# Output stages of a two-layer tower: the softmax denominators inverted once per row in a 128x256 tile and read back with repeated rows

**Trace summary.** The page is one execution under the profiler, slowest core; times in us unless marked ns, Lnnn a source line. Parts: engine busy times, 40 slices in busy tenths (PEclk is TensorE's granted clock), DMA queues, the critical chain, the costliest instruction groups (busy, mean ns, idle before and its releaser), DMA issues.

```text
span 2859.9 us, 46541 instructions
## 1 busy us (share of the span) xinstructions
PE 2104.1 (74%) x11683; PEld 1204.8 (42%) x11683; DVE 1851.5 (65%) x3813; ACT 1135.4 (40%) x1936; POOL 1253.5 (44%) x1404
## 2 busy tenths in 40 slices
PE   2659957489777699999996529926499999236773
PEld 1447734367534323333331329923144444135652
DVE  3935463645455588888885724438688888668782
ACT  1325533235533145555554114512155544314551
POOL 5300020300111278888886562444355555537144
PEclk9879979789888699999998559968699999657885
DMA  3555320745302611112112323313322222512332
GB/s 81 204 153 117 87 63 13 274 110 123 97 15 93 219 38 41 41 42 50 41 41 85 134 68 95 92 35 144 118 56 57 61 61 55 129 40 88 102 114 70
DMA packets 224369, 253.57 MB, mean 89 GB/s; under 512 B 31644, under 2 KB 157629, under 8 KB 223740
## 3 DMA queue, kind: packets, MB, share of 16 engines
q1 hardware_dynamic: 215004, 232.95, 28.6%
q0 software_dynamic: 9216, 18.89, 2.5%
HBM read 128.58 MB, written 122.33 MB: 88 GB/s over the span
## 4 chain that ended last, share of the span: by engine, by line
PE 46%; DVE 18%; issue 11%; POOL 8%; DMA 6%; ACT 4%; SPq 3%; DVEq 2%; POOLq 1%; ACTq 1%; PEldq 0%
PE bank L1171 7%; PE bank L1165 6%; PE bank L1101 6%; PE bank L1137 5%; PE bank L1157 3%; PE bank L1884 3%; DMA work<-work 2%; POOL rows_scr L1742 2%; DVE work L1292 2%; DVE work L467 2%; PE bank L1482 2%; POOL work L659 2%; PE bank L1489 2%; SPq L950 2%; POOL work L1751 2%
## 5 line engine op out<-in xcount | busy, mean ns | idle before, releaser
L1233 ACT ACTIVATE work<-bank 128x1024 f32<-128x1024 f32 (+2 forms) x704 | 522.4, 742 | 599.9 <-PE bank L1137 319.5
L1292 DVE TENSOR_REDUCE work<-bank 128x1 f32<-128x512 f32 (+1 forms) x896 | 537.7, 628 | 132.0 <-PE bank L1101 83.3
L921 POOL TENSOR_TENSOR r_work<-work 128x1024 fp32r<-128x1024 f32 (+4 forms) x256 | 431.5, 1689 | 81.3 <-ACT work L1233 80.7
L1101 PE MATMUL bank<-work 96*128 96x512 bf16 (+1 forms) x896 | 334.8, 377 | 52.0 <-DMA work<-v_scr 44.9
L1171 PE MATMUL bank<-r_work,vr_all 128*64 128x512 f32 (+1 forms) x896 | 297.2, 401 | 0.4 <-POOL r_work L921 0.4
L1165 PE MATMUL bank<-work 128*64 128x512 bf16 (+1 forms) x896 | 276.6, 378 | 27.7 <-ACT work L1246 22.7
L921 DVE TENSOR_TENSOR r_work<-work 128x1024 fp32r<-128x1024 f32 (+3 forms) x256 | 271.1, 1059 | 23.0 <-ACT work L1233 21.5
L1137 PE MATMUL bank<-work 99*128 99x512 bf16 (+1 forms) x896 | 269.6, 362 | 0.5 <-ACT work L1233 0.5
L1289 DVE TENSOR_REDUCE work<-bank 96x4 f32<-96x512 f32 x192 | 131.7, 687 | 151.1 <-PE bank L1096 145.5
L1751 POOL DMA_INDIRECT work<-made_scr,work x128 | 127.7, 998 | 226.2 <-DMA made_scr<-work 158.1
L659 POOL TENSOR_TENSOR work<-work 128x352 bf16<-128x352 f32 (+2 forms) x80 | 90.5, 1131 | 265.5 <-DVE work L786 265.5
(11 more groups left out here) (261 smaller groups left out, 4258.5 us busy)
## 6 DMA issues: line engine op xcount, KB each, us to landing
z_scr<-work SPq DMA_DIRECT2D x384, 64.0 KB, 2.0
work<-z_scr SPq DMA_DIRECT2D x96, 256.0 KB, 4.0
work<-k_stack SPq DMA_DIRECT2D x32, 444.0 KB
work<-q_stack SPq DMA_DIRECT2D x32, 432.0 KB
work<-rows_scr SPq DMA_DIRECT2D x108, 128.0 KB, 2.5
made_scr<-work SPq DMA_DIRECT2D x108, 128.0 KB
work<-q_stack SPq DMA_DIRECT2D x64, 192.0 KB
work<-k_stack SPq DMA_DIRECT2D x64, 192.0 KB
```

The lines of the kernel that those rows point to most:

```text
L921: eng.tensor_tensor(R["rest"][t % 4][:, lo:T], R["p"][t % 4][:, lo:T], R["high"][t % 4][:, lo:T], ALU.subtract).then_inc(S[name], 1)
L1101: last = pe.matmul(o[:, 0:w], R["q"][0:sr, j, t * P:(t + 1) * P], R["k"][0:sr, j, k0:k0 + w], start=True, stop=True)
L1233: act.activation(o, x, ACT.Exp, scale=SCALE).then_inc(S["exp"], 1)
L1292: ins = v.tensor_reduce(R["mh"][:, j % 4, t, k0 // CH:k0 // CH + 1], o[:, 0:w], AX_X, ALU.max)
```

**Old kernel.**

| what | value |
|---|---|
| median of three runs | 2867.99 us |
| the profiled execution's own time | 2861.67 us |
| its span | 2859.9 us |
| TensorE / VectorE busy | 2104.1 us (74%) / 1851.5 us (65%) |
| ScalarE / GpSimd busy | 1135.4 us (40%) / 1253.5 us (44%) |
| mean granted TensorE clock | 0.855 |
| window output phase of the first layer | 362.8 to 394.0 us of the span |
| full output phase | 1553.0 to 1599.1 us |
| causal output phase | 2456.7 to 2503.9 us |

**Task.**

```python
a = jax.nn.softmax(scores, axis=-1)
out = jnp.einsum('bhtw,btwhd->bthd', a, vg).reshape(B, Tt, E)   # window, two layers
x = x + (out @ Wo + bo)
...
z = jnp.einsum('bhqk,bhkc->bhqc', attn, v).transpose(0, 2, 1, 3).reshape(b, l, c)   # full
z = z @ w_end + b_end
...
att = jnp.where(causal, att, -jnp.inf)
att = jax.nn.softmax(att, axis=-1)
out = jnp.einsum('bgpij,bjgh->bgpih', att, v)
return jnp.transpose(out, (0, 2, 1, 3, 4)).reshape(b, t, c)   # causal
```

**Change tried.** The denominators' first copies (one row of 1024 per head) are read from z_scr[3] into one tile of 128 x 256. VectorE's reciprocal inverts it in place; two copies of the result are written to r_scr in memory, and each chunk reads its inverses from there, each row repeated for eight partitions (r_scr holds each row twice, which makes sixteen). ScalarE and GpSimd do nothing in the output phases any more; the sum of the first two numerator parts moves to VectorE, and the second product and the Newton factor are gone. SyncE issues the loads of the denominators, then the numerator loads of four chunks, then waits for the reciprocal.

```diff
--- before.py
+++ after.py
@@ -177,6 +177,7 @@
         k_ones = scratch("k_ones", (3, 1184), BF16)
         v_scr = scratch("v_scr", (B, H, P, 12 * HD))
         z_scr = [scratch(f"z_scr{x}", (U, HD, T)) for x in range(4)]
+        r_scr = scratch("r_scr", (U, 2, T))
         rows_scr = [scratch(f"rows_scr{x}", (tiles_in_half(E1) * SLOTS_IN_TILE, P)) for x in range(HALVES)]
         made_scr = [scratch(f"made_scr{x}", (tiles_in_half(E1) * SLOTS_IN_TILE, P)) for x in range(HALVES)]
 
@@ -1364,26 +1365,46 @@
         ou_n = take([OR, CH])
         ou_n1 = take([OR, CH])
         ou_n2 = take([OR, CH])
-        ou_d = take([OR, CH])
+        ou_r = take([OR, CH])
         ou_z = take([OR, CH])
-        ou_r = take([OR, CH])
-        ou_t = take([OR, CH])
-        OU_NAMES = ["n1", "n2", "log", "rec", "dr", "newton", "raw", "z", "mm", "x"]
-        OU_DMA = ["in0", "in1", "in2", "in3"]
+        ou_c = take([U * T // P])
+        OU_NAMES = ["rec", "n1", "n2", "z", "mm", "x"]
+        OU_DMA = ["sums", "back", "in0", "in1", "in2", "in3", "inv0", "inv1", "inv2", "inv3"]
 
         def out_in(S, l, c, parts):
 
             uses = NCH // OR
-            before = 2 * uses * (LAYERS if parts else l) + (4 * uses * (l - LAYERS) if parts else 0)
-            return S[f"in{c % OR}"], at(before + (4 if parts else 2) * (c // OR + 1), 16)
+            before = uses * l + (2 * uses * (l - LAYERS) if parts else 0)
+            return S[f"in{c % OR}"], at(before + (3 if parts else 1) * (c // OR + 1), 16)
+
+        def out_inverse(S, l, c):
+            return S[f"inv{c % OR}"], at(NCH // OR * l + c // OR + 1, 16)
+
+        def out_sums(l, scramble, parts):
+
+            if scramble:
+                sums = scrambled(z_scr[3]).rearrange("(b x y m) s h r -> x y h b (m s) r", x=2, y=2, m=2)
+                back = r_scr.rearrange("u e t -> (u e t)").rearrange("(n e x c) -> e x n c", n=U * 2, e=2, x=2)
+                into = [(ou_c[64 * x:64 * (x + 1), y * P:(y + 1) * P], sums[x, y, 0, :, :, :])
+                        for x in range(2) for y in range(2)]
+                return into, [(back[e, x], ou_c[64 * x:64 * (x + 1), :]) for e in range(2) for x in range(2)]
+            if parts:
+                sums = z_scr[3].rearrange("u d (q t) -> d u q t", q=4)[0, :, :, :]
+                back = r_scr.rearrange("u e (q t) -> e u q t", q=4)
+            else:
+                sums = z_scr[3].rearrange("u d (q t) -> d u q t", q=4)[0, :, :, :]
+                back = r_scr.rearrange("u e (q t) -> e u q t", q=4)
+            return [(ou_c, sums)], [(back[e], ou_c) for e in range(2)]
 
         def out_sp(sp, S, l, scramble=False, parts=True):
-            for c in range(NCH):
+            sums, back = out_sums(l, scramble, parts)
+
+            def rows_in(c):
                 b, g, s = c // 2, c % 2, S[f"in{c % OR}"]
                 if c >= OR:
                     sp.wait_ge(S["z"], at(l * NCH + c + 1 - OR))
-                for buf, src in ((ou_d, z_scr[3]), (ou_n, z_scr[0]), (ou_n1, z_scr[1]), (ou_n2, z_scr[2]))[
-                        0:4 if parts else 2]:
+                for buf, part in ((ou_n, 0), (ou_n1, 1), (ou_n2, 2))[0:3 if parts else 1]:
+                    src = z_scr[part]
                     if scramble:
 
                         rows = scrambled(src).rearrange("u s h r -> u (s h) r").rearrange(
@@ -1394,51 +1415,51 @@
                         sp.dma_start(buf[:, c % OR, :], src[b * H:(b + 1) * H, :, g * CH:(g + 1) * CH].rearrange(
                             "u d t -> (u d) t")).then_inc(s, 16)
 
-        def out_act(act, S, l, parts=True):
-
-            settled(act)
-            act.preload_act_table_set("natural_log_exp_and_others")
-            for c in range(NCH):
+            def inverse_in(c):
+                b, g = c // 2, c % 2
+                if scramble:
+                    rows = r_scr.rearrange("u e t -> (u e t)").rearrange("(b m n c) -> b m n c", b=B, m=2, c=CH
+                                                                         )[b, g].unsqueeze(1).broadcast_to([2 * H, H, CH])
+                else:
+                    rows = r_scr.rearrange("u e t -> (u e) t")[b * 2 * H:(b + 1) * 2 * H, g * CH:(g + 1) * CH
+                                                               ].unsqueeze(1).broadcast_to([2 * H, H, CH])
+                sp.dma_start(ou_r[:, c % OR, :], rows).then_inc(S[f"inv{c % OR}"], 16)
+
+            for dst, src in sums:
+                sp.dma_start(dst, src).then_inc(S["sums"], 16)
+            for c in range(OR):
+                rows_in(c)
+            sp.wait_ge(S["rec"], at(l + 1))
+            for dst, src in back:
+                sp.dma_start(dst, src).then_inc(S["back"], 16)
+            sp.wait_ge(S["back"], at(2 * l + len(back), 16))
+            for c in range(OR):
+                inverse_in(c)
+            for c in range(OR, NCH):
+                rows_in(c)
+                inverse_in(c)
+
+        def out_dve(v, S, l, bias, project=True, parts=True):
+            def first_two(c):
                 n, g = l * NCH + c, c % OR
-                act.wait_ge(*out_in(S, l, c, parts))
-                if c >= OR:
-                    act.wait_ge(S["z"], at(n + 1 - OR))
-                act.activation(ou_r[:, g, :], ou_d[:, g, :], ACT.Ln).then_inc(S["log"], 1)
-                act.wait_ge(S["log"], at(n + 1))
-                act.activation(ou_r[:, g, :], ou_r[:, g, :], ACT.Exp, scale=-1.0).then_inc(S["rec"], 1)
-
-        def out_pool(pool, S, l, parts=True):
-            for c in range(NCH):
+                v.wait_ge(*out_in(S, l, c, parts))
+                v.tensor_tensor(ou_n[:, g, :], ou_n[:, g, :], ou_n1[:, g, :], ALU.add).then_inc(S["n1"], 1)
+
+            def third(c):
+                n, g = l * NCH + c, c % OR
+                v.wait_ge(S["n1"], at(n + 1 - LAYERS * NCH))
+                v.tensor_tensor(ou_n[:, g, :], ou_n[:, g, :], ou_n2[:, g, :], ALU.add).then_inc(S["n2"], 1)
+
+            def z(c):
                 n, g = l * NCH + c, c % OR
                 if parts:
-                    pool.wait_ge(*out_in(S, l, c, parts))
-                    pool.tensor_tensor(ou_n[:, g, :], ou_n[:, g, :], ou_n1[:, g, :], ALU.add).then_inc(S["n1"], 1)
-                pool.wait_ge(S["rec"], at(n + 1))
-                if c >= OR:
-                    pool.wait_ge(S["z"], at(n + 1 - OR))
-                pool.tensor_tensor(ou_t[:, g, :], ou_d[:, g, :], ou_r[:, g, :], ALU.mult).then_inc(S["dr"], 1)
-                pool.wait_ge(S["dr"], at(n + 1))
-                settled(pool)
-                pool.tensor_scalar(ou_t[:, g, :], ou_t[:, g, :], -1.0, 2.0, ALU.mult, ALU.add
-                                   ).then_inc(S["newton"], 1)
-
-        def out_dve(v, S, l, bias, project=True, parts=True):
-            def raw(c):
-                n, g = l * NCH + c, c % OR
-                if parts:
-                    v.wait_ge(S["n1"], at(n + 1 - LAYERS * NCH))
-                    v.tensor_tensor(ou_n[:, g, :], ou_n[:, g, :], ou_n2[:, g, :], ALU.add).then_inc(S["n2"], 1)
                     v.wait_ge(S["n2"], at(n + 1 - LAYERS * NCH))
-                v.wait_ge(S["rec"], at(n + 1))
+                else:
+                    v.wait_ge(*out_in(S, l, c, parts))
+                v.wait_ge(*out_inverse(S, l, c))
                 if c >= OR:
                     v.wait_ge(S["mm"], at(n + 1 - OR))
-                v.tensor_tensor(ou_z[:, g, :], ou_n[:, g, :], ou_r[:, g, :], ALU.mult).then_inc(S["raw"], 1)
-
-            def z(c):
-                n, g = l * NCH + c, c % OR
-                v.wait_ge(S["raw"], at(n + 1))
-                v.wait_ge(S["newton"], at(n + 1))
-                v.tensor_tensor(ou_z[:, g, :], ou_z[:, g, :], ou_t[:, g, :], ALU.mult).then_inc(S["z"], 1)
+                v.tensor_tensor(ou_z[:, g, :], ou_n[:, g, :], ou_r[:, g, :], ALU.mult).then_inc(S["z"], 1)
 
             def add(c):
                 n, g = l * NCH + c, c % OR
```

More of the change, by code:

```diff
@@ L1452, in add @@
                     v.tensor_tensor(x, x, ou_z[:, g, :], ALU.add).then_inc(S["mm"], 1)
-            for c in range(NCH + 3):
-                if c >= 3:
-                    add(c - 3)
+            v.wait_ge(S["sums"], at(l + (4 if not project else 1), 16))
+            settled(v)
+            v.reciprocal(ou_c, ou_c).then_inc(S["rec"], 1)
+            for c in range(NCH + 2):
+                if parts and c < NCH:
+                    first_two(c)
+                if c >= 2:
+                    add(c - 2)
+                if parts and c < NCH:
+                    third(c)
                 if c < NCH:
-                    raw(c)
-                if 1 <= c <= NCH:
-                    z(c - 1)
+                    z(c)
         def out_pe(pe, S, l, wo):
@@ L2363, in _ @@
                 phase_end(pool, "attn", l)
-                out_pool(pool, OU, l, parts=False)
                 phase_end(pool, "out", l)
@@ L2373, in _ @@
             phase_end(pool, "attn0")
-            out_pool(pool, OU, LAYERS)
```

(4 more changed lines are left out.)

**Forecast.** GpSimd was taken to pace the full output phase and stretch VectorE; afterwards an uncovered inverse chain heads each phase. Savings of 4 us per window phase and 10 each for full and causal gave 2868 - 28 = 2840 us, range 2828 to 2855.

**After the run.** New time over old: 0.9913, so faster.

The changed kernel takes 2845.21 us, the median of four runs (2841.37 to 2850.33), against 2870.85 us for the kernel before in four runs (2865.67 to 2876.09), the three of the table above and one more. The ratio is 0.9913 with a 95% interval of 0.9896 to 0.9931: 20 to 30 us faster. The profiled execution took 2841.37 us at a span of 2839.6 us, 20.3 us less than the span before.

A forecast was written before the change was run, and what follows sets the result against it.

The forecast's parts named there:

- the sum of 28: Four output phases together: two window phases saving 4 us each, full and causal 10 each; 2868 - 28 = 2840 us.
- GpSimd sets the pace of the full phase at 4.0 us a chunk, and VectorE's time is stretched by its company: Full phase before: GpSimd 32.1 us for 8 chunks; VectorE 34.4 us, stretched; the phase takes 46.1 us.
- The reciprocal takes about 1.8 us: Head of each phase: eight times 0.35 us for 32 columns is 2.8, less a fixed part about 1.8 us.
- The first product comes at 10 us in a window phase, 12 in the full one and 16 in the causal one: Phase head: sums loaded, inverted, written, read back uncovered; write and read 2.5 to 3 us each, behind twelve loads in full and causal.
- the sum has 24: Full phase after its first product at 12 us: eight chunks at 2.8 less sums done beforehand, plus 3 tail, ending about 36.
- An inverse replaces a denominator, so the loads stay just hidden: Loads per chunk: bytes unchanged; a full chunk's four loads arrive 2.7 us apart, against VectorE's 2.8 us a chunk.
- the forecast's way to the slow side: Repeated-row reads take 4 us a chunk beside numerator loads, phases 10 to 12 us longer each, about 2912 us; slower at 0.05.
- A window phase saves 4: Window phase: 10 us head, one product, eight TensorE chunks at 1.7, 2 us tail: 26.5 to 27.5 instead of 31.2.

**Why the prediction was right, and which of its steps missed.**

The main cause of the outcome: before, the output phases were paced by the Newton step for the reciprocal, two GpSimd instructions and a second VectorE product per chunk, and by what GpSimd's company did to VectorE. Taking that work away is worth about 50 us, and the way in which the change does it, by a trip of the inverses through memory and by reads with repeated rows, gives 32 us back. The sums of the four phases in the profiles: 155.4 us before; 102.5 with the kernel after but without inversion, write and read back; 125.9 with the trip, but with distinct rows read (the inverses are made and not used); 134.8 as changed. So -52.9 for the work of GpSimd and ScalarE and VectorE's second product gone, +23.4 for the trip, +9.0 for repeated rows: -20.5. Of the 9.0, the 2.4 of the causal phase also hold a change in the size of the pieces read.

- **2840 us, 28 less, with 2828 to 2855 as the range; faster at 0.88.** Measured 2845.2 and 25.6 less between the medians, with an interval of 20 to 30. Direction and size hold. In the profiled executions the four phases save 20.5 us, so the sum of 28 was somewhat high; the other 5 us between the medians are in no phase of these two profiles.
- **GpSimd sets the pace of the full phase at 4.0 us a chunk, and VectorE's time is stretched by its company.** The stretching is right; that GpSimd alone sets the pace is not shown. In the middle of the full phase before, a chunk takes 4.35 us (GpSimd's add starts at 1580.11 and again at 1584.46), and neither engine has a gap but GpSimd's own 0.20 us:

```profile
1580.11 1.69 POOL L1415 TENSOR_TENSOR work<-work 128x512 f32<-128x512 f32 x1
1580.60 1.74 DVE L1441 TENSOR_TENSOR work<-work 128x512 f32<-128x512 f32 x1
1581.75 1.72 POOL L1419 TENSOR_TENSOR work<-work 128x512 f32<-128x512 f32 x1
1582.26 0.74 DVE L1448 SCALAR_TENSOR_TENSOR xT<-bank,vec_a,xT 128x512 f32<-128x512 f32 x1
1582.92 1.09 DVE L1430 TENSOR_TENSOR work<-work 128x512 f32<-128x512 f32 x1
1583.66 0.83 POOL L1422 TENSOR_SCALAR work<-work 128x512 f32<-128x512 f32 x1 [0.20 <-POOL work L1419]
1584.05 0.98 DVE L1435 TENSOR_TENSOR work<-work 128x512 f32<-128x512 f32 x1
1584.46 1.69 POOL L1415 TENSOR_TENSOR work<-work 128x512 f32<-128x512 f32 x1
```

The two engines set the pace together. With the Newton step alone left out of the kernel before, on both of them, the phases sum to 107.7 us instead of 155.4; how much of the 47.7 belongs to GpSimd's part and how much to VectorE's second product was not separated. With two GpSimd products a chunk that nothing waits for added to the changed kernel (one in the window phases), the gain is gone at a ratio of 1.0006, VectorE's product goes back from 0.69 to 1.22 us in the mean, and the four phases are 23.9 us longer.
- **The reciprocal takes about 1.8 us.** It took 1.75. The fixed part that the estimate takes off 2.8 us stands in no row before; the two measured sizes, 0.35 us for 32 columns and 1.75 for 256, give 0.15.
- **The first product comes at 10 us in a window phase, 12 in the full one and 16 in the causal one.** This step failed: they come at 11.3 and 10.9, at 17.4 and at 20.2. The forecast knew that the write stands behind twelve numerator loads, but gave write and read 2.5 to 3 us each. In the full phase SyncE is busy issuing the loads until 7.2 us, the write then takes 6 us to land, and the first read 3.5. In the causal phase the twelve loads, in 512-byte pieces, keep SyncE until 11.5 us; the write is through at 16.8 and the first product starts 3.4 us later. The full and causal phases saved 4.5 and 3.9 us instead of 10 each; of the 5.5 and 6.1 us that are missing, 5.4 and 4.2 are there when the first product starts. From the first product to its end the full phase took 24.1 us where the sum has 24; the causal one took 23.1 where it has 21. The Trainium skill, page DMA: Bandwidth & Descriptors, section "Queues, rings and completion order", states that a transfer's semaphore increment lands only after every earlier write from the same DMA engine. The trace agrees: in the full phase the write lands in 6.1 us behind twelve loads, and with three loads ahead of it in 2.0 to 2.2. Plain waiting for its turn in the queue would look the same.
- **An inverse replaces a denominator, so the loads stay just hidden.** The bytes are the same, their time is not. Late in the full phase VectorE waits 0.33, 1.20 and 0.92 us for loads, and the last chunks follow each other at 3.9 and 3.6 us instead of the 2.7 of the forecast; with distinct rows these three waits are gone and the phase is 3.9 us shorter. In the causal phase the last chunks come 4.1 and 4.0 us apart where the sum has 3.5. Slow reads of repeated rows were the forecast's way to the slow side, at 4 us a chunk; they exist, but at 9 us in all instead of some 70.
- **A window phase saves 4.** It saved 5.8 and 6.3. The sum took TensorE at 1.7 us a chunk, 13.6 in all, its time at a granted clock of 0.5, the lower of its two levels (1.2 GHz). In the changed kernel the matmuls of the first three to four chunks follow each other without a gap (6.41 us for eight passes in the first layer), the granted clock of the phase is 0.66 and 0.72 instead of 0.51 and 0.52, and a pass goes from 1.06 us down to 0.59. From its first pass to its last TensorE needs 12.4 and 12.1 us, and the tail is about 1 us instead of 2. The prediction read the clock of a phase in which TensorE waited after every chunk, and kept it for one in which it does not at first. The two window phases saved 4 us more than forecast, which hid a part of the miss in the other two. The terms of that sum also add up to 26.3 us and not to 26.5 to 27.5.

That the place of the write in SyncE's order alone is the trouble was believed after the result and is refuted: with the write issued ahead of three chunks' loads, at 4.5 us instead of 7.2, the phases are 4.8 us longer together, as the reads of the inverses then queue behind nine loads and the first product of the full phase comes at 19.1 us. Two things stay open. An order in which these reads too go ahead of the loads, or one in which another engine issues them, was not tried. And why a repeated row reads slower than a distinct one is not known. That the repetition does most of it, and not the place of the small tensor, rests on repeated reads from z_scr[3], the denominators' own tensor: 26.9 and 24.8 us for the window phases and 40.0 for the full one with repeated rows, 23.8, 23.6 and 37.6 with distinct ones, against 25.3, 24.8 and 41.4 in the changed kernel.

**What to carry to other kernels.**

Before moving a computation off GpSimd or onto another engine, look for VectorE instructions with two SBUF inputs that run beside it: their stretched mean is part of what goes away, and it comes back with any GpSimd work that is put into the gap. A small tensor that goes through memory and back at the head of a phase costs far more than two latencies when it shares a queue with bulk loads: here 4.1 to 7.3 us a phase with the inversion. Count what is issued ahead of each of the two legs. And price a load by its rows, not only by its bytes: the same 256 KB came later when each row was read eight times.

**What the runs showed of the hardware.**

- Reads of 256 KB in 2 KB rows, each repeated for eight partitions, took 3.6 us from the issue of the first to its use, against 2.7 for distinct rows, in a window phase whose earlier loads had landed. The window and full phases, of eight chunks each, were 1.1 to 3.9 us longer with them.
- SyncE needed 6.5 us to issue twelve loads of 256 KB (0.54 each) and 9.0 us where the rows come in pieces of 512 bytes (0.75 each); the write behind them was issued only then, at 7.2 and 11.5 us of the phase.
- Idle GpSimd products that nobody waits for cost 23.9 us over the four phases, more than the 20.5 that the whole change had saved there. With two a chunk the full phase took 7.2 us more than without them, and the causal one, where every VectorE product and sum has two SBUF inputs, 10.8 more.
- VectorE's reciprocal took 0.35 us for 128x32 and 1.75 for 128x256.
